# Eight cores, a macaron layer: Wo's matmuls paced differently at the beginning of each block, LN1's second pass behind its own first pass, three pieces of W1 by 256 rows

## The diff under test

It does three things. In `post_rows`, the second pass of LN1 of tile `tt` is now put down one unit after the first pass of the same tile; before, it followed the first pass of tile `tt + 1`. In `post_fill`, the first three pieces of W1 (`fg` 0, 1, 2) instead of the first two are worked through in two halves of 256 rows, first all of them on rows 0 to 255 (tiles 0 and 1), then on rows 256 to 511. In `phase_b`, the rate of fills in a block is now 4.2 for units 0 to 4 and, in blocks 1 to 3, at least 6.5 for units 5 to 17; before, it was at least 4.5 for units 0 to 5.

```diff
         rss = [None] * 4
-        for tt in range(5):
-            if tt < 4:
-                yield from self.need(("wo", b, tt), 1)
...
-                if tt == 3:
-                    yield 0
-            if tt:
-                k, sg = self.row_stage()
-                rs, trp, tsub = rss[tt - 1]
-                tx = s.on("vector", lambda e, j=tt - 1, rs=rs, sg=sg: e.scalar_tensor_tensor(
-                    sg, Y[j], rs, ga[:, D:2 * D], ALU.mult, ALU.add), wait=[trp, tsub] + self.stag_free[k])
-                tr = s.dma("sync", "tr%d" % k, HTt[:, :, 128 * tt - 128:128 * tt], sg,
-                           wait=[tx] + self.ht_free, transpose=True)
...
+        for tt in range(4):
+            yield from self.need(("wo", b, tt), 1)
+            c, mv = self.small_mv()
+            yield from self.ln_stats(s, Y[tt], mv, [self.tok(("wo", b, tt))])
+            tst = self.t_stats
+            t = s.on("vector", lambda e, tt=tt, mv=mv: e.scalar_tensor_tensor(
+                Y[tt], Y[tt], mv[:, 0:1], ga[:, 0:D], ALU.subtract, ALU.mult), wait=[tst, tga])
+            yield 1.28
+            trs = self.ln_rs(s, mv, c[2], c[3], [tst])
+            rss[tt] = c[2]
+            yield 0
+            k, sg = self.row_stage()
+            tx = s.on("vector", lambda e, tt=tt, rs=c[2], sg=sg: e.scalar_tensor_tensor(
+                sg, Y[tt], rs, ga[:, D:2 * D], ALU.mult, ALU.add), wait=[trs, t] + self.stag_free[k])
+            tr = s.dma("sync", "tr%d" % k, HTt[:, :, 128 * tt:128 * tt + 128], sg,
+                       wait=[tx] + self.ht_free, transpose=True)
+            self.stag_free[k] = [tr]
+            self.put(("xt1", b, tt), tr)
+            yield 1.28
...
-                order = [(fg, fc, lo, 256) for lo in (0, 256) for fg in (0, 1) for fc in range(4)] + order[8:]
+                order = [(fg, fc, lo, 256) for lo in (0, 256) for fg in (0, 1, 2) for fc in range(4)] + order[12:]
...
                 rate = max(left - keep, 0) / max(128 - u - resv, 1)
-                if u < 6:
-                    rate = max(rate, 4.5)
+                if u < 18:
+                    rate = max(rate, 6.5) if tb and u > 4 else 4.2 if u < 5 else rate
                 credit += rate * (2.8 if u % 16 == 2 else 0.88)
```

More of the change, by code:

```diff
@@ L923, in post_rows @@
             t = s.on("vector", lambda e, tt=tt: e.scalar_tensor_tensor(
-                Y[tt], Y[tt], rss[tt][0], gb, ALU.mult, ALU.add), wait=[tx, self.tok_gb])
+                Y[tt], Y[tt], rss[tt], gb, ALU.mult, ALU.add), wait=[tx, self.tok_gb])
             yield 1.28
```

## The program it belongs to

```python
def _L0_attn_ref(tokens, ...):
    x_attn = _attention(tokens, ...)            # 16 heads of 64, ends in  A @ Wo + bo
    x = _layernorm(tokens + x_attn, ln1_g, ln1_b)          # LN1
    y = relu(x @ W1 + b1) @ W2 + b2                        # d_ff = 4096
    return _layernorm(y + x, ln2_g, ln2_b)

def _L0_ffn_ref(x, Ws1, Ws2, ...):
    out_shared = square(relu(x @ Ws1)) @ Ws2
    ...                                  # routed part: its weights are truncated to integers
    return out_shared + out_routed

x = x + 0.5 * _L0_ffn_ref(_layernorm(x), ...)
x = x + _L0_attn_ref(_layernorm(x), ...)
x = x + 0.5 * _L0_ffn_ref(_layernorm(x), ...)
```

## The kernel as it stood

| what | value |
|---|---|
| median of 3 runs | 1472.01 us (1470.12 to 1521.51) |
| the profiled execution: its time / its span on the slowest core | 1472.74 / 1471.2 us |
| spans of the 8 cores | 1447.5 to 1471.2 us |
| TensorE matmul (PE) busy | 1302.5 us, 89% of the span |
| ScalarE (ACT) busy | 832.0 us, 57% |
| VectorE (DVE) busy | 790.7 us, 54% |
| chain that ended last | PE 70%, DMA 8%, DVE 8%, ACT 6%, issue 6% |
| mean granted TensorE clock of the slowest core | 0.964 |

### One profiled run, no edit

The page is one execution under the profiler, slowest core; times in us unless marked ns, Lnnn a source line. Parts: engine busy times, 40 slices in busy tenths (PEclk is TensorE's granted clock), DMA queues, the critical chain, the costliest instruction groups (busy, mean ns, idle before and its releaser), DMA issues.

```text
span 1471.2 us, 20223 instructions; the slowest of 8 cores (1447.5 to 1471.2 us)
## 1 busy us (share of the span) xinstructions
PE 1302.5 (89%) x6452; PEld 609.8 (41%) x6452; DVE 790.7 (54%) x1272; ACT 832.0 (57%) x1157; POOL 38.3 (3%) x68
## 2 busy tenths in 40 slices
PE   3779679999989999998899999988999999779985
PEld 2334224444433544443335444334454444444432
DVE  5745214554467644358585443775834449670074
ACT  4555337777755765765557567555675666512211
POOL 1011100000000000000000000000000000000000
PEclk9989999999999999999999999999999999999997
DMA  9957989999923522214544222146432323674433
GB/s 238 196 125 140 133 121 131 133 116 115 129 75 105 170 75 101 81 73 154 168 132 128 76 96 90 55 161 211 126 115 74 106 76 78 212 224 171 145 130 116
DMA packets 115214, 187.64 MB, mean 128 GB/s; under 512 B 55822, under 2 KB 92692, under 8 KB 104088
## 3 DMA queue, kind: packets, MB, share of 16 engines
q1 hardware_dynamic: 86536, 154.74, 34.8%
q0 software_dynamic: 28560, 31.45, 17.8%
HBM read 178.86 MB, written 45.09 MB: 152 GB/s over the span
## 4 chain that ended last, share of the span: by engine, by line
PE 70%; DMA 8%; DVE 8%; ACT 6%; issue 6%; SPq 2%; DVEq 0%; ACTq 0%; POOL 0%; POOLq 0%
PE PS L243 70%; DMA Y<-widea 3%; ACT EB L806 2%; DMA HT<-SG 2%; DMA VV<-x 1%; DVE AT L846 1%; DVE EB L812 1%; DMA Y<-SG 1%; DVE Y L1000 1%; DVE sm L224 1%; DVE SG L912 1%; SPq L68 1%; SPq L66 1%; DVE sm L226 1%; ACT RT L842 1%
## 5 line engine op out<-in xcount | busy, mean ns | idle before, releaser
L806 ACT ACTIVATE EB<-PS 128x1024 bf16<-128x1024 f32 x512 | 520.4, 1022 | 323.1 <-PE PS L243 319.8
L812 DVE TENSOR_TENSOR EB<-EB,DP 128x1024 bf16<-128x1024 bf16 x512 | 352.5, 690 | 423.2 <-ACT EB L806 421.8
L243 PE MATMUL PS<-RG,H 128*128 128x512 bf16 x1280 | 314.3, 387 | 28.0 <-ACT H L1033 8.9
L243 PE MATMUL PS<-EB,VV 128*128 128x512 bf16 x1024 | 309.6, 384 | 22.1 <-DVE AT L846 19.1
L243 PE MATMUL PS<-HT,RG 128*128 128x256 bf16 (+1 forms) x1536 | 289.0, 334 | 29.7 <-DMA HT<-SG 13.1
L243 PE MATMUL PS<-QP,KT 128*128 128x512 bf16 x1024 | 309.5, 384 | 5.4 <-ACT EB L806 3.8
L243 PEld LDWEIGHTS PS<-HT,RG 128*128 128x128 bf16 x1536 | 153.3, 100 | 151.5 <-issue 39.0
L243 PEld LDWEIGHTS PS<-RG,H 128*128 128x128 bf16 x1280 | 125.8, 99 | 187.8 <-issue 46.0
L243 PEld LDWEIGHTS PS<-QP,KT 128*128 128x128 bf16 x1024 | 100.4, 99 | 132.0 <-issue 16.1
L243 PEld LDWEIGHTS PS<-EB,VV 128*128 128x128 bf16 x1024 | 96.9, 99 | 139.6 <-issue 47.1
L1033 ACT ACTIVATE H<-PS,sm 128x512 bf16<-128x512 f32 (+1 forms) x160 | 94.8, 599 | 72.6 <-PE PS L243 72.0
(11 more groups left out here) (124 smaller groups left out, 826.1 us busy)
## 6 DMA issues: line engine op xcount, KB each, us to landing
RG<-wcW SPq DMA_DIRECT2D x64, 1024.0 KB, 4.9
RG<-wcWo SPq DMA_DIRECT2D x8, 1024.0 KB, 11.3
wcW<-W1a POOLq DMA_DIRECT2D x8, 1024.0 KB, 22.7
wcW<-W2a POOLq DMA_DIRECT2D x8, 1024.0 KB, 19.8
Y<-x1sp SPq DMA_DIRECT2D x16, 512.0 KB, 4.1
XT<-x1sp SPq DMA_DIRECT2D x16, 512.0 KB, 4.6
RG<-wcS SPq DMA_DIRECT2D x8, 1024.0 KB, 6.7
out<-Y SPq DMA_DIRECT2D x16, 512.0 KB, 3.6
```

Of the source, the lines that this page charges most:

```text
L243: return s.on("tensor", lambda e: e.matmul(out, lhsT, rhs, start=first, stop=last, skip_group_check=True), wait=wait, inc=inc)
L806: te = s.on("scalar", lambda e: e.activation(eb, po, AF.Exp, bias=-12.0, scale=1.0), wait=[tm, self.e_free[k], self.tok_consts])
L812: self.tok_p[k] = s.on("vector", lambda e: e.tensor_tensor(eb3, eb3, dp, ALU.mult), wait=[te, self.tok_dp])
```

## Forecast, written ahead of the run

The prediction took TensorE to bound the kernel, with holes at Wo's end and after the last attention unit. Gains of 7 + 7 less 3.5 us cost, about 11 us, gave 1461 us, 8 times in 10 between 1450 and 1472.

## Measured

Faster: a run takes 1.5% less time than it did.

| | before | after |
|---|---|---|
| median, us | 1471.07 | 1448.8 |
| ratio to the kernel before | 1 | 0.985 (95% interval 0.9812 to 0.9887) |
| spans of the 8 cores, us | 1447.5 to 1471.2 | 1429.0 to 1442.9 |
| PE / ACT / DVE busy on the slowest core, us | 1302.5 / 832.0 / 790.7 | 1279.6 / 833.9 / 787.6 |

The account below looks back on a forecast made before the run.

Parts of the forecast that it names:

- the holes behind Wo: End of Wo in blocks 0, 1 and 2: TensorE stands 3.25 us each; with clock about 14 us, half counted, 7 us.
- the price of the clock: Half clock after two of three waits at Wo's end, 2 us each; some 3 us more after the last attention unit.
- The cost: W1 matmuls of 256 columns instead of 512: 0.028 us more per pair, 4 blocks x 32 pairs, 3.5 us.
- a higher rate from unit 5 on finishes Wo by unit 17: Attention blocks: denser fills end Wo without the lump drained before TensorE's 3.25 us wait for AT; gain counted 7 us.
- the prediction's 7 us: After the last attention unit: 7 of 10 us (7.5 idle, some 3 clock) gained by LN1's earlier second pass and three pieces.
- The way to the other side: Wo stretch: VectorE fills up, AT comes later, three blocks lose 3 us each, loads eat the end's gain: about 1478 us.

## Looking back

### Why the prediction was wrong in its size, and in what closes the holes

The forecast was 1461 us (1450 to 1472), 10 to 11 us less than before; measured were 1448.8 us, 22 us less (ratio 0.985, 0.9812 to 0.9887). The direction was right, the forecast gain half of the measured one. Two steps failed. The sum had no term for the end of blocks 1 and 2, where TensorE waited for the shared expert's first weights, Ws1 (3.91 and 3.31 us): with the place of that one load put back, the kernel took 1460.07 us. And it let the wrong part of the change close the holes behind Wo, the higher rate of fills: with the rate alone the kernel took 1470.06 us, as before. That the kernel with that load put back comes out near the forecast is partly luck, since the way in which the holes behind Wo close was wrong and the price of the clock too small.

**Main cause.** TensorE bounds the kernel, and the change fills or removes its holes of 3 to 6 us, at three places: behind Wo in blocks 1 to 3 (3.25 us each, while AT is made), at the beginning of the shared expert in blocks 1 and 2 (3.91 and 3.31 us, waiting for Ws1), and after the last attention unit (5.98 us, waiting for a transpose, 2.03 us after). Most of these holes cost twice, since the clock falls to half behind them; behind one of the three at Wo it did not. The account of one core from its first attention unit to its end: 1260.7 us became 1237.4 us; idle time of TensorE fell by 9.0 us, the busy time of its matmuls by 14.3 us, although the change cuts some into two. With everything in the change but the old place of the Ws1 load the kernel took 1460.07 us, with everything but the earlier second pass of LN1 1475.87 us.

**The term that was mis-sized: the clock.** The prediction's sum, taken apart, has about 10 us for idle time (half of 9.75 us at Wo, 0.7 of 7.5 us at the end), about 4 us for the clock (half of 4 us, 0.7 of 3 us) and 3.5 us of cost. Measured were 9.0 us of idle time, nearly that term, but by luck: at the three places just named 20.9 us of waiting went or shrank away (9.75, 7.2 and 3.95 us), and other waits took about 12 us back, 9.2 us of them W1's matmuls of 256 columns waiting for ScalarE's ReLU, which they hardly did before. The busy time fell by 14.3 us net of the cost, where the prediction had 4 - 3.5, next to nothing. It had looked for the clock only behind the holes it was counting, two behind Wo and one at the end. The mean granted clock of that core told more: 0.964 over 1471.2 us, at levels of 1 and one half, is 2 x 0.036 x 1471.2 = 106 us at 1.2 GHz, and after, 0.980 over 1429.0 us, 57 us. Nearly 50 us less ran at half rate. By the same sum some 6 of them lie in the stage before attention (clock 0.93 over 210.5 us, then 0.94 over 191.6 us), which is not part of this account; the other 40 or so are worth up to 20 us. The 106 us were there to read beforehand, though not which part of them would go.

**The cost was too high.** Of 3.5 us, 1.2 are seen: a matmul of 256 columns takes 129.8/1024 = 0.127 us after, one of 512 takes 156.1/640 = 0.244 us, 0.010 us more for each of 128 pairs. The 0.135 us that the prediction used were a mean over matmuls that partly ran at half clock.

**A step that failed: "a higher rate from unit 5 on finishes Wo by unit 17" and so closes the hole.** With the new rate alone the kernel took 1470.06 us against 1470.24 us, and the hole was still 3.25 us. Wo's end in a lump was not what made it. The value matmuls of the next pair of heads wait for AT in any case, and what matters is whether other matmuls may run in that time. W1 is let in three units after the transpose of tile 1 is put down; the earlier second pass of LN1 puts it down sooner, and in the changed kernel 28 W1 matmuls stand in the gap. The rate counts only after that: with LN1 and the pieces but the old rate the kernel took 1456.23 us, and TensorE waited 4.04 us there for W1's second piece, whose load went out 3.9 us after Wo's last matmul, behind a transpose in SyncE's queue; with the rate it goes out 0.14 us after it, in front of that transpose. LN1's new order alone was not run. So the parts do not add up: the rate alone brought nothing, rate and pieces lost 6 us, rate and LN1 brought 1 us (ratio 0.9982, 0.9959 to 1.0005), all three 22 us.

**A place that was not looked at: the load of Ws1.** The prediction read the beginning of the blocks and the part after attention, not the end of the blocks, where 3.91 and 3.31 us were lost; the profile before held the first as 3.9 us of idle time put down to VectorE. None of the edited lines speaks of this load. With LN1's new order and the third piece together it is put into SyncE's queue before a transpose that has to wait, instead of behind it. Put back behind, in the changed kernel, it cost 11 us; put in front, in the kernel before, it brought 5 us.

**After attention** the prediction's 7 us were 6.0 us on core 7 and 6.9 us by the median over the cores, and for its reasons: the first wait shrank from 5.98 to 2.03 us, and the third piece covers the rest (without the third piece a wait of 3.23 us opens).

**The way to the other side** that was named, VectorE filling up at the end of Wo, did not come: it was busy 26.05 of 32 us there, as before (26.72).

**Left open.** Block 3's hole behind Wo went too, and yet it took 278.0 us against 277.1; W1 waits there 1.33 and 2.03 us for ScalarE now, and what else it lost was not followed up. The new rate also has a price that no term held: with it alone blocks 0 and 3 are 1.8 and 3.9 us longer than before (medians over the cores), and in the changed kernel block 0 is 3.0 us longer.

### What to carry to other kernels

Count the time at half clock over the whole span before pricing single holes: the mean granted clock gives it in one line, and here the busy time gave more (14.3 us) than the idle time (9.0 us). For a hole, ask which other work was allowed to run in it, and which condition held that work back; making the work before it denser did nothing alone here. Where one program order feeds an in-order DMA queue from several generators, look after every change at what stands in front of each weight load: a transpose that waits holds back a load that could go.

### What the runs showed of the hardware

The clock fell to half behind many waits of TensorE of 2.5 to 6 us, but not behind all: after 3.31 us at unit 117 the next pair took 1.06 us instead of 0.59 us, while at unit 18 of attention block 3 the pair after a wait of 3.25 us took 0.59 us where the same wait in attention blocks 1 and 2 was followed by 1.01 us, and after 1.34 us of waiting for ScalarE at unit 18 it took 0.59 us. In the changed kernel one and the same wait of 2.54 us, at the same place of blocks 2 and 3, was followed once by half rate and once by full rate (three matmuls, core 7):

```profile
698.83 1.44 PE L243 MATMUL PS<-RG,H 128*128 128x512 bf16 x3 [2.54 <-DVE rt L1096]
...
973.33 0.81 PE L243 MATMUL PS<-RG,H 128*128 128x512 bf16 x3 [2.54 <-DVE rt L1096]
```

So the length of one wait does not tell alone what it costs. That a wait for data can drop TensorE to 1.2 GHz, so that the work behind it is slow as well, is also what the Trainium skill says ("TensorE: Matmul & The Clock Gate", section "HAM oscillation — how this bites in real kernels"); for some of the waits just named the trace agrees, for others as long it shows no such price.

A wait in SyncE's queue is passed on to whatever is put behind it: the load of Ws1 went out 0.15 us after the transpose (967.65 + 1.23 to 969.03 us) that had waited for ScalarE to write its `SG` (done at 967.52 us). In front of it, it went out 5.0 us before the transpose (931.62 and 936.63 us).
